# Router logits by expert, a later weight piece on ScalarE, and identity products on TensorE in one fused transformer block

## The chip, the cores and the metric

The kernel is one program on all 8 cores of one Trainium2 chip. The metric is device microseconds of the slowest core, the median of the runs. The cores don't talk to each other: each computes 256 of the 2048 output tokens.

## The reference

One transformer block with adaptive layer norm, in float32, on 4 sequences of 512 tokens, width 512. Cut to what matters:

```
sa, ca, ga, sb, cb, gb = (silu(c) @ wmod) in six rows       # ga, gb kept away from zero
h = layernorm(x) * (1 + ca) + sa
x = x + ga * attention(h)            # 16 heads of 32, rotary, causal, output projection
h = layernorm(x) * (1 + cb) + sb     # "the second norm"
logits = h @ Wr                                             # 512 x 8: the router
weights = zone rule on sigmoid(logits / temperature), fall back to the two best, normalise
gate, up = h @ Wg[e], h @ Wu[e]      # 8 experts of 512, all of them for every token
gate, up += (h @ Ga[e]) @ Gb[e], (h @ Ua[e]) @ Ub[e]        # low rank 64, experts 0 and 1
out_e = (silu(gate) * up) @ Wd[e]  (+ low rank, experts 0 and 1)
x = x + gb * sum_e weights[:, e] * out_e
```

## The kernel before, in words

Each core takes one half of one sequence's queries (every second token, 256 of them in two tiles of 128), and all 512 tokens as keys. Every float32 product is made of three products of a rounded part and a rest (`three`, lines 1052 to 1054): high by high, high by rest, rest by high. So each weight piece (128 x 1024, 512 KB) is loaded by SyncE into one of 6 raw slots (line 291 and others), rounded by ScalarE (`high(k)`, line 454) and the rest is computed by VectorE or GpSimd (`low(k)`, lines 662 and 356). The pieces that matter here are numbered 12 to 16: 12 is the low-rank factor of expert 0, 13 and 14 the second halves of its gate and up weights, 15 and 16 the first halves of expert 1's. `EARLY` is 16. All loads are issued from SyncE's queue in one fixed order, each waiting until the `low` of the piece 6 places before it has freed its slot.

Each engine has its own program, an order written out by hand; they meet in semaphores. Around the change the orders are these.

**TensorE.** The output projection (`project`) leaves the residual sums in two PSUM banks and signals `out_ready`. Then it transposes the normed tokens of tile 0, four 128 x 128 blocks (line 1332), each pair after its half of the norm; then those of tile 1; `h2t_ready` tells ScalarE. Then come the first factors of the low-rank products of experts 0 and 1 (`low_rank_high`, lines 1213 and 1214, 16 matmuls, and `low_rank_low`, line 1220, 8 matmuls; the first four can begin when half of the high parts of tile 1 is there, `h2_hi_dve`), the router logits (`logits(t)`: for each token tile, the tokens are the stationary operand and the 8 columns of the router the moving one, 12 matmuls of 128 x 8 per tile), then `gate_up` of expert 0 in two halves, the first half of expert 1's, and `down(0)`. `down(0)` begins when VectorE has the rest of the middle activations (`mid_lo_done`), and its last four matmuls (lines 1278 and 1279) wait for `lora_low(("down", 0))` of VectorE (line 797). From there on the stages of the 8 experts follow one another.

**ScalarE.** In the second norm: `deviation` of tile 0 (line 518), `high(14)`, `deviation` of tile 1, `high(15)`, then the modulation of the transposed tokens (line 616), four chunks of tile 0 and three of tile 1; two copies of the residual (line 620), a table load, the high parts of the low-rank factors (`lora_high`, lines 535 and 536), the router's exponential, `high(16)`, and on.

**VectorE.** In the second norm: residual sums, statistics, `second_norm(t)` (line 678); then `h2_high`, `h2_low` (lines 922 and 927) and one chunk of the modulation (line 690); `low(12)`, `low(13)`; then `lora_low` of expert 0 (line 797), `low(14)`, `lora_low` of expert 1, `low(15)`, `router_logits` (it waits for `lg_ready`, line 956 copies the logits from PSUM), `router_distance`, `low(16)`, `router_zone`, three more `low`, and then per half expert `gate_times_up` (line 806), `mid_low` (line 811), the `low` of the pieces whose slots are free, and in between the rest of the router in small steps; in the third of them `lora_low(("down", 0))`.

Of the kernel before, what the change touches and what calls it, by code (L numbers as in the profile page):

```python
# [118 lines left out]
def adaln_program(nc, dram, out):  # L119
    with ExitStack() as ctx:  # L120
# [56 lines left out]
        sd, rstd, eps, spare = sb("sd", [P, NT]), sb("rstd", [P, NT]), sb("eps", [P, 1]), sb("spare", [P, 1])  # L177
        mx = sb("mx", [P, NQ, HG])

        z_blocks, zinv = (flat_rope[:, n * D:n * D + Q] for n in (2, 3))  # L180
# [40 lines left out]
            sem(n) for n in ("o_hi_done", "o_lo_done", "out_ready", "x2_done"))  # L221
        own_kept, h2t_ready, h2_act, h2_dve, h2_hi_dve, h2_lo_done, lg_ready = (
            sem(n) for n in ("own_kept", "h2t_ready", "h2_act", "h2_dve", "h2_hi_dve", "h2_lo_done", "lg_ready"))
        r_act, r_dve, g_step = sem("r_act"), sem("r_dve"), sem("g_step")
# [53 lines left out]
        with nc.Block() as block:  # L278
# [167 lines left out]
            def _(act):  # L446
# [158 lines left out]
                for t in range(NQ):  # L605
                    deviation(NT + t + 1, slice(t, t + 1))
                    high(EARLY - 2 + t)

# [13 lines left out]
                for e in range(NL):  # L622
                    lora_high(("ag", e))
                act.wait_ge(r_dve, R_Z)
                nc.scalar.activation(ra[:, :], ra[:, :], ACT.Exp, scale=-1.0).then_inc(r_act, 1)
# [20 lines left out]
            def _(dve):  # L646
# [3 lines left out]
                def step(ins):  # L650

                    steps[0] += 1
                    ins.then_inc(r_dve, 1)
                    dve.wait_ge(r_dve, steps[0])
# [297 lines left out]
                def router_logits():  # L952

                    step(V.reciprocal(rtemp[:, :], temp_in))
                    dve.wait_ge(lg_ready, NQ)
                    step(V.tensor_copy(rb[:, :], ps[:, BD, 0:NQ * NE]))
                    step(V.tensor_scalar(ra[:, :], rb[:, :], rtemp[:, 0:1], None, ALU.mult))
                    assert steps[0] == R_Z
# [87 lines left out]
            def _(pe):  # L1046
# [26 lines left out]
                def transposes(t):  # L1073
                    pe.wait_ge(xn_done, t + 1)
                    for c in range(NC):
                        last = nc.tensor.transpose(ps[:, BS + c, t * P:(t + 1) * P], x[:, t, c * P:(c + 1) * P], ident)  # L1076
                        if t == NT - 1:
                            last.then_inc(lnt_ready, 1)

                def qk_tile(g):  # L1080

# [115 lines left out]

                def logits(t):

                    pe.wait_ge(wr_lo_done, 1)  # L1200
                    tok = slice(t * P, (t + 1) * P)
                    three(ps[:, BD, t * NE:(t + 1) * NE],
                          [(h2_hi[:, c, tok], h2_lo[:, c, tok], wr_hi[:, c * NE:(c + 1) * NE], wr_lo[:, c * NE:(c + 1) * NE])
                           for c in range(NC)]).then_inc(lg_ready, 1)

# [17 lines left out]
                def gate_up(e, half):  # L1223
                    n = 2 * e + half
                    for m, (name, bk, read, ready) in enumerate((("g", BG, silu_done, g_ready), ("u", BU, mid_done, u_ready))):
# [7 lines left out]
                        for f in range(2):  # L1233
# [4 lines left out]
                            if e < NL:  # L1238
# [5 lines left out]
                                mm(dst, hi(("gub", e))[:, o_:o_ + P], factors, start=False, stop=False)  # L1244
                                last = mm(dst, lo(("gub", e))[:, o_:o_ + P], factors, start=False, stop=True)
                        last.then_inc(ready, 1)

# [78 lines left out]
                for t in range(NQ):  # L1326
                    project(t, [NC - 1]).then_inc(out_ready, 1)
                for t in range(NQ):
                    for c in range(NC):
                        if c % 2 == 0:  # L1330
                            pe.wait_ge(xn_done, NT + 2 * t + c // 2 + 1)
                        last = nc.tensor.transpose(normed(t, c), xn2[:, t, c * P:(c + 1) * P], ident)
                    last.then_inc(h2t_ready, 1)

                for e in range(NL):
# [3 lines left out]
                for e in range(NL):  # L1339
                    low_rank_low(("ag", e), ("ag", e), slice(0, F), h2_lo)  # L1340
                for t in range(NQ):
                    logits(t)
                for stage in ffn_stages()[NL:]:
# [85 lines left out]
```

## Time and profile before

| | us |
|---|---|
| median of 2 runs | 280.48 (279.89 and 281.07) |
| profiled execution, its time | 281.6 |
| its span on the slowest core (core 2) | 280.0 |
| spans of the 8 cores | 272.4 to 280.0 |

The time is that of the slowest core, and 1.6 us of the profiled execution lie outside its span. The profiled execution is 1.1 us over the median. TensorE is busy for 86% of the span, VectorE for 67%, ScalarE for 50%, GpSimd for 21%. A line with an L is a line of the kernel; PE, PEld, DVE, ACT, POOL and SP are TensorE's matmuls, its weight loads, VectorE, ScalarE, GpSimd and SyncE. PEclk and "clock" are the TensorE clock that was granted, as a share of 2.4 GHz: in these rows it is 1.00 or 0.50 (1.2 GHz), and a value between is a stretch that holds some of each.

### The profile page before, as it was taken

Reading aid. Unit: us, or ns where it says so; the run is one execution under the profiler, and the core shown is the slowest. Engines: PE = TensorE matmul, PEld = TensorE weight load, DVE = VectorE, ACT = ScalarE, POOL = GpSimd, SP = SyncE. Lnnn points to the kernel's source line nnn. Section 1 sums busy time; section 2 is a strip of 40 time slices with the busy share of each in tenths; the row PEclk is TensorE's granted clock in tenths of the full one; section 3 lists DMA queues with packets and bytes.
Section 4 is the critical chain, followed back from the end, with each engine's and each line's share of the span. In section 5 each row is a group of like instructions: output and inputs, shape, how many; then the busy total and the mean of one; then the engine's idle time right before and its main releaser. Section 6 shows DMA issues by size and latency. Waiting matters only on the chain.

```text
span 280.0 us, 5241 instructions; the slowest of 8 cores (272.4 to 280.0 us)
## 1 busy us (share of the span) xinstructions
PE 240.0 (86%) x1724; PEld 211.0 (75%) x1724; DVE 188.5 (67%) x304; ACT 139.8 (50%) x234; POOL 59.2 (21%) x43
## 2 busy tenths in 40 slices
PE   0073998699996998379999899999999999999994
PEld 0063787487675776169999699898998989999982
DVE  1397699599793534776877788587966766673255
ACT  2263773367577467762845437553646534641200
POOL 5066354744566533300000000000000000000000
PEclk9995799799999589857999999999999999999999
DMA  5999777979959740406485464686466557000001
GB/s 124 249 312 298 271 229 194 335 177 240 264 141 302 288 141 11 150 10 218 163 248 192 152 214 164 243 287 218 135 245 209 167 164 273 19 0 2 0 0 75
DMA packets 16298, 49.88 MB, mean 178 GB/s; under 512 B 1808, under 2 KB 3088, under 8 KB 16272
## 3 DMA queue, kind: packets, MB, share of 16 engines
q1 hardware_dynamic: 16272, 49.55, 56.9%
q8 instruction: 14, 0.23, 0.3%
q14 instruction: 12, 0.10, 0.1%
HBM read 45.88 MB, written 3.67 MB: 177 GB/s over the span
## 4 chain that ended last, share of the span: by engine, by line
PE 55%; DMA 15%; DVE 13%; issue 7%; ACT 5%; SPq 2%; POOL 1%; DVEq 1%; ACTq 0%; POOLq 0%
PE ps L1052 15%; PE ps L1053 15%; PE ps L1054 15%; DMA stk<-qk_scratch 5%; DMA qk_scratch<-qkh 4%; DVE w_lo L662 4%; DMA hx<-qk_scratch 3%; DMA xv<-in_x 3%; PE ps L1122 2%; PE ps L1183 2%; SPq L309 1%; PE ps L1124 1%; PE ps L1213 1%; ACT probs L616 1%; PE ps L1214 1%
## 5 line engine op out<-in xcount | busy, mean ns | idle before, releaser
L1052 PE MATMUL ps<-hx,w_hi 128*128 128x256 f32 (+1 forms) x288 | 84.4, 293 | 4.2 <-DVE hx L699 4.2
L1053 PE MATMUL ps<-hx,w_hi 128*128 128x256 f32 (+1 forms) x288 | 83.7, 291 | 0.0
L1054 PE MATMUL ps<-hx,w_lo 128*128 128x256 f32 (+1 forms) x288 | 83.6, 290 | 0.0
L662 DVE TENSOR_TENSOR w_lo<-raw,w_hi 128x1024 fp32r<-128x1024 f32 x54 | 63.8, 1226 | 12.8 <-ACT w_hi L454 12.1
L454 ACT ACTIVATE w_hi<-raw 128x1024 fp32r<-128x1024 f32 (+1 forms) x62 | 61.0, 1032 | 10.2 <-PE ps L1054 6.5
L1052 PEld LDWEIGHTS ps<-hx,w_hi 128*128 128x128 f32 x288 | 55.2, 192 | 6.6 <-issue 5.6
L1053 PEld LDWEIGHTS ps<-hx,w_hi 128*128 128x128 f32 x288 | 55.4, 192 | 1.0
L1054 PEld LDWEIGHTS ps<-hx,w_lo 128*128 128x128 f32 x288 | 55.3, 192 | 0.9
L550 ACT ACTIVATE stk<-probs 128x512 fp32r<-128x512 f32 x16 | 10.1, 632 | 51.1 <-DVE probs L806 51.1
L1054 PE MATMUL ps<-w_hi,stk 128*128 128x512 f32 x72 | 28.5, 396 | 0.0
L1053 PE MATMUL ps<-w_lo,stk 128*128 128x512 f32 x64 | 25.3, 396 | 0.0
L1052 PE MATMUL ps<-w_hi,stk 128*128 128x512 f32 x64 | 25.3, 395 | 0.0
L811 DVE TENSOR_TENSOR stk<-probs,stk 128x512 fp32r<-128x512 f32 x16 | 11.1, 692 | 13.9 <-ACT stk L550 13.9
L356 POOL TENSOR_TENSOR w_lo<-raw,w_hi 128x1024 fp32r<-128x1024 f32 (+1 forms) x8 | 16.7, 2105 | 12.7 <-ACT w_hi L454 10.0
L806 DVE TENSOR_TENSOR probs<-rope,ps 128x512 f32<-128x512 f32 x16 | 11.0, 686 | 12.5 <-PE ps L1054 11.7
L509 ACT ACTIVATE probs<-ps 128x448 f32<-128x448 f32 (+1 forms) x24 | 12.3, 525 | 10.0 <-PE ps L1150 5.3
L1076 PE MATMUL ps<-tab,xv 128*128 128x128 f32 x16 | 3.6, 417 | 14.6 <-DVE xv L678 14.6
L1054 PEld LDWEIGHTS ps<-w_hi,stk 128*128 128x128 f32 x72 | 13.5, 188 | 3.3
L1122 PE MATMUL ps<-stk 96*128 96x512 f32 (+1 forms) x24 | 11.2, 515 | 5.2 <-DMA stk<-qk_scratch 5.2
L723 DVE TENSOR_REDUCE mx<-ps 128x1 f32<-128x512 f32 x16 | 10.8, 688 | 7.1 <-PE ps L1124 6.9
L361 POOL TENSOR_TENSOR probs<-probs 128x256 f32<-128x256 f32 x12 | 10.6, 897 | 19.0 <-DVE probs L742 19.0
L1076 PEld LDWEIGHTS ps<-tab,xv 128*128 128x128 f32 x16 | 3.3, 227 | 14.6 <-issue 14.6
(186 smaller groups left out, 430.9 us busy)
## 6 DMA issues: line engine op xcount, KB each, us to landing
raw<-in_pieces SPq DMA_DIRECT2D x72, 512.0 KB, 5.0
qk_scratch<-qkh SPq DMA_DIRECT2D x8, 384.0 KB, 6.4
stk<-qk_scratch SPq DMA_DIRECT2D x6, 256.0 KB, 6.1
stk<-qk_scratch SPq DMA_DIRECT2D x3, 384.0 KB, 5.1
xv<-in_x SPq DMA_DIRECT2D x4, 256.0 KB, 5.3
trig<-in_trig SPq DMA_DIRECT2D x1, 768.0 KB, 10.4
stk<-qk_scratch SPq DMA_DIRECT2D x6, 128.0 KB, 5.8
hx<-qk_scratch SPq DMA_DIRECT2D x2, 256.0 KB, 7.9
```

The source lines that it names most:

```text
L356: nc.gpsimd.tensor_tensor(*split_low(pool, k)).then_inc(lo_pool, 1)
L361: nc.gpsimd.tensor_tensor(mod_sum[:, m % 4, 0, :], mod_sum[:, m % 4, 0, :], mod_sum[:, m % 4, 1, :], ALU.add)\
L454: nc.scalar.activation(w_hi[:, k % NSLOT, 0:width(k)], raw[:, PLACE[WEIGHTS[k]] % NRAW, 0:width(k)], ACT.Copy).then_inc(hi_done, 1)
L509: nc.scalar.activation(probs[:, (u // 3) % 2, u % 3, 0:seen], ps[:, BT + u % 2, 0:seen], ACT.Exp, scale=SCALE)\
L662: V.tensor_tensor(*split_low(dve, k)).then_inc(lo_dve, 1)
L723: last = V.tensor_reduce(mx[:, 1, j:j + 1], ps[:, BS + u, :], AX.X, ALU.max, negate=True)
L806: V.tensor_tensor(mid[:, n % 2, :], sg[:, n % 2, :], ps[:, BU + n % 2, :], ALU.mult).then_inc(mid_done, 1)
L811: V.tensor_tensor(mid_lo[:, e % 2, 2 * c:2 * c + 2, :].rearrange("p f q -> p (f q)"), mid[:, n % 2, :], mid_hi[:, e % 2, 2 * c:2 * c + 2, ...
L1052: mm(out_ap, l_hi, r_hi, start=start and n == 0, stop=False)
L1053: mm(out_ap, l_hi, r_lo, start=False, stop=False)
L1054: last = mm(out_ap, l_lo, r_hi, start=False, stop=stop and n == len(parts) - 1)
L1122: mm(ps[:, BS + u, c0:c0 + keys], stk_of(g)[0:KHL, j, S + t * P:S + (t + 1) * P], stk_of(g)[0:KHL, j, 0:keys], start=True, stop=False)
```

## The change

Three edits.

- **Router logits by expert.** The weights of the router become the stationary operand (8 columns) and all 256 tokens the moving one: 12 matmuls instead of 24, into 8 rows of PSUM. ScalarE copies these rows to SBUF (`lge`), and TensorE transposes them back, two small transposes, after the first 14 matmuls of `gate_up` of expert 0. `router_logits` reads them from the next bank.
- **ScalarE's tokens ahead of a weight piece.** `high(15)` moves from ahead of the modulation of the tokens to behind `lora_high`, ahead of the copy of the logits. `high(14)` stays.
- **Identity products.** TensorE multiplies the 128 x 128 float32 identity by itself, 10 times ahead of the transposes of tile 0, 7 times ahead of those of tile 1 and 4 times behind them. Nobody reads the results.

```diff
@@ scalar
                 for t in range(NQ):
                     deviation(NT + t + 1, slice(t, t + 1))
-                    high(EARLY - 2 + t)
+                    if t == 0:
+                        high(EARLY - 2)
...
                 for e in range(NL):
                     lora_high(("ag", e))
+                high(EARLY - 1)
+                act.wait_ge(lge_ready, 1)
+                nc.scalar.activation(lge[:, :], ps[0:NE, BD, 0:Q], ACT.Copy).then_inc(lge_done, 1)
                 act.wait_ge(r_dve, R_Z)
@@ vector
                     dve.wait_ge(lg_ready, NQ)
-                    step(V.tensor_copy(rb[:, :], ps[:, BD, 0:NQ * NE]))
+                    step(V.tensor_copy(rb[:, :], ps[:, BD + 1, 0:NQ * NE]))
@@ tensor
+                def keep_busy(bank, n):
+
+                    for _ in range(n):
+                        mm(ps[:, bank, 0:P], ident, ident, start=True, stop=True)
...
-                def logits(t):
+                def logits_by_expert():
 
                     pe.wait_ge(wr_lo_done, 1)
-                    tok = slice(t * P, (t + 1) * P)
-                    three(ps[:, BD, t * NE:(t + 1) * NE],
-                          [(h2_hi[:, c, tok], h2_lo[:, c, tok], wr_hi[:, c * NE:(c + 1) * NE], wr_lo[:, c * NE:(c + 1) * NE])
-                           for c in range(NC)]).then_inc(lg_ready, 1)
+                    three(ps[0:NE, BD, 0:Q],
+                          [(wr_hi[:, c * NE:(c + 1) * NE], wr_lo[:, c * NE:(c + 1) * NE], h2_hi[:, c, :], h2_lo[:, c, :])
+                           for c in range(NC)]).then_inc(lge_ready, 1)
+
+                def logits_by_token():
+
+                    pe.wait_ge(lge_done, 1)
+                    for t in range(NQ):
+                        nc.tensor.transpose(ps[:, BD + 1, t * NE:(t + 1) * NE], lge[:, t * P:(t + 1) * P], ident[0:NE, 0:NE])\
+                          .then_inc(lg_ready, 1)
...
+                            if n == 0 and m == 0 and f == 0:
+                                logits_by_token()
...
-                for t in range(NQ):
+                for t, pause in enumerate((10, 7)):
+                    keep_busy(BV, pause)
                     for c in range(NC):
                         if c % 2 == 0:
                             pe.wait_ge(xn_done, NT + 2 * t + c // 2 + 1)
                         last = nc.tensor.transpose(normed(t, c), xn2[:, t, c * P:(c + 1) * P], ident)
                     last.then_inc(h2t_ready, 1)
+                keep_busy(BV, 4)
...
-                for t in range(NQ):
-                    logits(t)
+                logits_by_expert()
```

## Rows read from the trace of the kernel before

**Rows 1.** The page, part 2: TensorE's granted clock in 40 equal slices.

```profile
PEclk9995799799999589857999999999999999999999
```

**Rows 2.** The cores: the span and mean granted clock of the second slowest.

```profile
core 7: 276.1 us, clock 0.944
```

**Rows 3.** Stretches of core 2: busy us and count of each engine, clock, DMA.

```profile
113.50:116.30 2.80, 0.04 (x1) 0.00 (x0) 2.49 (x7) 2.17 (x3) 1.55 (x1) 1.00 0.14 40
...
122.00:127.20 5.20, 5.07 (x24) 5.11 (x25) 3.26 (x4) 3.17 (x6) 0.00 (x0) 0.50 0.28 76
127.20:129.90 2.70, 2.70 (x27) 2.70 (x26) 2.12 (x4) 1.14 (x4) 0.00 (x0) 1.00 0.75 246
130.60:134.00 3.40, 3.40 (x19) 3.40 (x18) 2.42 (x8) 1.18 (x2) 0.00 (x0) 0.50 0.59 183
134.00:151.00 17.00, 17.00 (x146) 17.00 (x146) 12.95 (x25) 10.90 (x17) 0.00 (x0) 1.00 0.64 212
160.00:280.00 120.00, 115.97 (x820) 107.68 (x818) 79.19 (x97) 49.68 (x63) 0.00 (x0) 1.00 0.41 141
```

**Rows 4.** Core 2's instructions in order of time, second norm: start, us, what.

```profile
116.34 0.99 PE L1332 MATMUL ps<-tab,rope 128*128 128x128 f32 x4 [2.80 <-DVE rope L678]
...
117.63 0.29 ACT L518 ACTIVATE sd<-mv,eps 128x1 f32<-128x1 f32 x1 [1.50 <-DVE mv L670]
117.83 1.04 ACT L454 ACTIVATE w_hi<-raw 128x1024 fp32r<-128x1024 f32 x1
...
118.78 2.23 ACT L616 ACTIVATE probs<-ps,modT 128x128 f32<-128x128 f32 x6
...
118.99 1.11 PE L1332 MATMUL ps<-tab,rope 128*128 128x128 f32 x4 [1.66 <-DVE rope L678]
...
119.67 0.29 DVE L922 CAST hx<-probs 128x256 fp32r<-128x256 f32 x1 [0.37 <-ACT probs L616]
...
122.13 0.55 PE L1213 MATMUL ps<-hx,w_hi 128*128 128x256 f32 x1 [2.03 <-DVE hx L922]
```

**Rows 5.** Core 2 in order of time, low-rank factors and VectorE; then a page group.

```profile
126.83 0.38 ACT L535 ACTIVATE stk<-ps 64x256 fp32r<-64x256 f32 x1 [2.00 <-PE ps L1220]
...
127.70 0.86 DVE L797 TENSOR_TENSOR stk<-ps,stk 64x256 fp32r<-64x256 f32 x2 [1.83 <-ACT stk L536]
...
149.12 0.69 DVE L811 TENSOR_TENSOR stk<-probs,stk 128x512 fp32r<-128x512 f32 x1 [0.83 <-ACT stk L550]
...
158.97 0.43 DVE L797 TENSOR_TENSOR stk<-ps,stk 64x256 fp32r<-64x256 f32 x1
...
L662 DVE TENSOR_TENSOR w_lo<-raw,w_hi 128x1024 fp32r<-128x1024 f32 x54 | 63.8, 1226 | 12.8 <-ACT w_hi L454 12.1
```

**Rows 6.** Core 2, TensorE in the down projection of expert 0, in order of time.

```profile
151.29 0.28 PE L1213 MATMUL ps<-stk,w_hi 128*128 128x256 f32 x1
...
158.06 0.40 PE L1054 MATMUL ps<-w_hi,stk 128*128 128x512 f32 x1
159.54 0.47 PE L1278 MATMUL ps<-w_hi,stk 128*128 128x512 f32 x1 [1.08 <-DVE stk L797]
```

**Rows 7.** Core 6, the same place: an instruction, and three stretches in the columns of rows 3.

```profile
151.25 0.51 PE L1278 MATMUL ps<-w_hi,stk 128*128 128x512 f32 x1 [2.09 <-DVE stk L797]
...
120.00:148.80 28.80, 28.09 (x218) 26.84 (x217) 22.34 (x50) 13.54 (x20) 0.00 (x0) 1.00 0.71 217
149.00:151.20 2.20, 0.16 (x1) 0.00 (x0) 1.28 (x4) 1.98 (x4) 0.00 (x0) 1.00 0.03 11
151.50:154.90 3.40, 3.40 (x14) 3.06 (x14) 2.81 (x7) 2.27 (x3) 0.00 (x0) 0.51 0.41 137
```

**Rows 8.** Core 2, float32 matmuls that are no transposes: two groups, one count.

```profile
18.93 0.58 PE L1062 MATMUL ps<-ones,probs 128*128 128x1 f32 x4 [0.77 <-POOL probs L361]
...
66.53 1.02 PE L1070 MATMUL ps<-probs,ones 128*128 128x256 f32 x4
...
L1070 PE MATMUL ps<-probs,ones x8: 377/379/454, 66.5 to 68.7; 128*128 128x256 f32 x8
```

More of the change, by code:

```diff
@@ L178, in adaln_program @@
         mx = sb("mx", [P, NQ, HG])
+        lge = sb("lge", [NE, Q])
         z_blocks, zinv = (flat_rope[:, n * D:n * D + Q] for n in (2, 3))
@@ L221, in adaln_program @@
             sem(n) for n in ("o_hi_done", "o_lo_done", "out_ready", "x2_done"))
-        own_kept, h2t_ready, h2_act, h2_dve, h2_hi_dve, h2_lo_done, lg_ready = (
-            sem(n) for n in ("own_kept", "h2t_ready", "h2_act", "h2_dve", "h2_hi_dve", "h2_lo_done", "lg_ready"))
+        own_kept, h2t_ready, h2_act, h2_dve, h2_hi_dve, h2_lo_done, lge_ready, lge_done, lg_ready = (
+            sem(n) for n in ("own_kept", "h2t_ready", "h2_act", "h2_dve", "h2_hi_dve", "h2_lo_done", "lge_ready", "lge_done", "lg_ready"))
         r_act, r_dve, g_step = sem("r_act"), sem("r_dve"), sem("g_step")
```

## The prediction

> **What bounds the kernel now.** I read the page's clock row first, then the cores, then stretches of the slowest core around the change, then its instructions there in order of time, and last the same place on another core.
>
> The clock row shows one dip late in attention, at 91 to 98 us, and another at the second norm; after it TensorE runs at full clock to the end [rows 1]. Core 2 ends the kernel at 280.0, 3.9 us behind the next one, core 7 [rows 2]; the time is read from core 2. The norm has pauses: TensorE is idle from 113.5 to 116.3 at clock 1.00 [rows 3]. The clock is then 0.50 for the whole low-rank block, 122.0 to 127.2, and 1.00 for the logits at 127.2 to 129.9. Right behind those, whose moving operand has 8 columns, it is 0.50 again, 130.6 to 134.0 [rows 3]. So the change aims at three visible losses: pauses, low-rank products at half clock, and half clock behind thin logits.
>
> Who pays for them? VectorE waits 1.83 us for the first low-rank factors, and starts on them at 127.70 [rows 5]. From there to 158.97 no row of VectorE waits for TensorE: it waits only a few tenths at a time for ScalarE, as the 0.83 in front of L811, and its queue is otherwise full. TensorE is *ahead* of it: it finishes the down projection's 24th wide matmul at about 158.3 and then waits for VectorE's L797; L1278 starts at 159.54 after 1.08 us of wait [rows 6]. From 160 to 280 us TensorE has no wait that counts and clock 1.00 [rows 3]. So the set of facts to keep: **up to L1278 VectorE's queue sets the time, behind it TensorE's.** A microsecond saved on TensorE between 127 and 159 is worth nothing; one saved ahead of 127.70 is worth one as long as VectorE can take it.
>
> **ScalarE's tokens.** The deviation of tile 1 ends at 117.92 (117.63 + 0.29), the piece then holds ScalarE and the tokens start at 118.78: six, 0.37 each, in 2.23 [rows 4]. Without the piece they start 0.86 earlier. VectorE gives back a little: its second half of the norm ends near 119.3, and L922, which waited 0.37 for ScalarE, starts at 119.67 [rows 4]. The second L922 waited as well. Between these the chain to `h2_low` of tile 1 comes forward by 0.7: that is 0.86 less a tenth or two for the transposes of tile 1, which end at 120.10 (118.99 + 1.11) whatever ScalarE does. Bounds 0.4 and 0.86; I take 0.7. The moved piece costs ScalarE its 1.04 us behind `lora_high`, where it has nothing queued but the router; its rest is due on VectorE 3.0 us after the first factors (two L797 pairs of 0.86 and a `low` of 1.23 [rows 5]), and ScalarE needs 2.6 from there (four parts of 0.38, then the piece), so it is in time. Its slot is freed by the same `low(15)`, so SyncE's queue, which waits for that, moves with VectorE and not against it. Nothing of GpSimd's is passed.
>
> **Identity products.** The trace has no 128-column float32 product. Each such call is two records (L1070: 4 calls, 8 records), and a record starts (1.02 - 0.38)/3 = 0.213 us after the one before at 256 columns and (0.58 - 0.25)/3 = 0.11 at one column, both at full clock [rows 8]. 128 columns lie between: 0.11 if columns and weight load overlap, 0.16 if they add. I take 0.11, since at 256 columns the 0.213 leaves nothing for the load. Per product 0.22, bounds 0.22 and 0.32. Ten are 2.2 us in a pause of 2.80; seven are 1.5 from about 117.2, against the next transposes at 118.99, 1.66 of wait [rows 4]; four are 0.9 in the 2.03 ahead of L1213 [rows 4]. All fit with 0.1 to 1.1 to spare. With the upper price the first pause is overrun by 0.4 and the second by 0.5.
>
> The Trainium skill ("FP8 and Floating Point Precision", section TensorE Precision Notes) says that a true float32 product takes four passes through the array. If each pass were a record with a weight load of its own, ten products would take 4.4 us and overrun the first pause by 1.6; the rows have two records per call, so two passes share one, and the sum stays at 2.2.
>
> What they buy is that the clock may stay at 1.00 through the low-rank block. It was 1.00 throughout the first pause, and fell after it [rows 3]; with the products TensorE is at work for about three quarters of the norm. The block has 24 matmuls at about 0.213 each now (24 in 5.2 us) and would have them at 0.117 (146 in 17.0 us at clock 1.00) [rows 3]. They start 0.7 earlier, at 121.4, wait once more for the last `h2_high`, and the first factors (20 matmuls in) are ready near 124.2. ScalarE was idle for 2.00 us ahead of L535 [rows 5], and what it does before comes forward by the 0.7, so L535 moves from 126.83 to 124.3, 2.5 earlier. VectorE has its own `low(12)` and `low(13)` in front, so it can take the 0.7 of above and the 1.83 that it waited, no more: **L797 moves by at most 2.55 us, to 125.15** [rows 5]. That is the whole gain on VectorE.
>
> **Logits by expert.** 24 matmuls take 2.6 us at most (27 in 2.70); 12 of 256 columns at full clock take 1.4 [rows 3], and with them busy the half-clock stretch of 3.4 us goes, worth 1.7. Against that: ScalarE's copy (0.4), two small transposes, a wait of TensorE for ScalarE. TensorE would be at the transposes at about 127.5, when ScalarE (factors to 125.9, piece to 126.9, copy to 127.3) has just finished; VectorE asks for the logits 4.2 us behind its first L797 (two pairs of 0.86 and two `low` of 1.23 [rows 5]), at 129.3, so 1.4 us of cover behind the transposes. Queued behind ScalarE's new wait are the router's exponential and `high(16)`, both later. I cost all of it at nothing, and for the same reason the 2.9 us that TensorE gains here are worth nothing. If the cover on VectorE were gone, each tenth would count in full.
>
> **Where TensorE's lead goes.** TensorE leaves the low-rank block 2.6 earlier, then gains 1.2 and 1.7: it would reach the down projection 5.5 us earlier, at 145.8 instead of 151.29 [rows 6]. Its input, the rest behind L811, is ready at 149.12 + 0.69 - 2.55 = 147.3 [rows 5]: a new wait of 1.5. From there 7.0 us to the last wide matmul [rows 6], so 154.4, and L1278 at 159.54 - 2.55 = 156.99: a second wait of 2.6. What is late next is again VectorE's queue.
>
> That second wait has a price. Core 6 shows it already: it had no half clock behind its logits (1.00 from 120.0 to 148.8), it came to L1278 early, waited 2.09 for L797, and then ran at 0.51 from 151.5 to 154.9, where nothing covers it: 3.4 us at half, 1.7 lost [rows 7]. Core 2 with 1.08 of wait kept its clock [rows 3, 6]. With 2.6 the fall is as likely as not: bounds 0 and 1.7, I take half, 0.85. The first new wait, 1.5, is nearer to core 2's, and a fall there would only shorten the second wait.
>
> **Sum.** On the profiled execution 281.6 - 2.55 + 0.85 = 279.9. That execution is 1.1 over the median of the runs, so 280.48 - 1.7 = 278.8. Its own range is 277.9 (no fall) to 279.7 (full fall).
>
> **Rivals.**
>
> *The products don't hold the clock.* For it: nothing in the trace shows what such products count for, and the transposes alone at 116.3 and 119.0 didn't hold it. Against: with them TensorE is idle for 0.7 us at a time or less, and at L1278 the clock stayed through 1.08 [rows 6]. Then only the 0.7 of the tokens comes through, TensorE still gains 1.7 + 0.7 by dense logits, waits some 2.4 at L1278, and half of the 1.7 goes: no gain or 0.1 loss, range -0.7 to +1.0, at **280.4**. The Trainium skill ("TensorE: Matmul & The Clock Gate", Part 4: PE-mode transpose) says that a transpose doesn't count as busy the way a matmul does. The fall behind four transposes and an idle pause agrees, and if products of the identity counted no more than that, this rival would be the outcome.
>
> *The products overrun the pauses (slower).* At 0.43 each (both records at 0.213, as at half clock) ten take 4.3, the first transposes come 1.5 late, those of tile 1 about 2.6 late, and the four behind them another 1.7: the low-rank block starts at 124.4 instead of 122.13. If the clock isn't full there, that is +2.3 us on L797 and at the end: **282.8**. It decides from a product above 0.28 in the first pause. The one-column row at full clock speaks against it; only a clock that has already fallen makes the price.
>
> *The early dip is chance.* Core 2 is last because of its dip at 91 to 98 us [rows 1], in a stage that the change doesn't touch. If no core has it in the runs after, the next core ends at 276.1, 3.9 earlier [rows 2]: **274.9**. Against: the runs before lie within 1.2 us of each other.
>
> *The queue gives more or less than I think*: a gain of 3 to 3.5 if VectorE's small waits shrink too, or of under 0.7 if the logits come late. No single time.
>
> **How the numbers follow.** Forecast 0.58; the products don't hold 0.18; overrun 0.07; no dip 0.08; the rest 0.09. The range must hold the forecast's 277.9 to 279.7 with the scatter of the runs (0.6) on both sides and the first rival's 280.4 and what is above it to 281.2; downward I stop at 276.8, which leaves out the missing dip, and upward the overrun. 2% is 5.6 us, about what a measurement of this kernel tells from no change. Only the missing dip with the gain on top gets there: faster 0.08. Slower by as much needs an overrun twice as dear: 0.03. The same: 0.89.
>
> **What would show each step.** Right: clock 1.00 from the norm's first pause through the logits; the identity records 0.11 apart, transposes of both tiles at 116.3 and 119.0 as now (relative to the end of the projection); L616's first start 0.9 earlier; VectorE's wait ahead of L797 gone and L797 2.5 earlier; no VectorE wait at the copy of the logits; a wait of 1.5 ahead of the first L1213 of the down projection and of 2.6 ahead of L1278; on some cores a half-clock stretch behind it. Wrong: half clock at L1213; transposes late; VectorE waiting for the logits; TensorE's waits not grown, which would mean that VectorE wasn't the bound and the gain is nearer to 5; or a fall of the clock in a place not named here.

## The result and the profile after

| | before | after |
|---|---|---|
| median of the runs, us | 282.22 (10 runs, 279.17 to 283.91) | 277.72 (11 runs) |
| profiled execution, its time | 281.6 | 276.69 |
| its span on the slowest core | 280.0 (core 2) | 275.2 (core 7) |
| spans of the 8 cores | 272.4 to 280.0 | 269.9 to 275.2 |

The ratio is 0.9862, 95% 0.9815 to 0.991: 3.9 us faster, 2.5 to 5.2. The interval leaves out no change, but the gain is under the 2% from which a kernel is called faster, so the class is "the same". The time of before rose from 280.48 (2 runs) to 282.22 with more runs. Two runs of the changed kernel, 288.5 and 290.3, in which two cores had a mean clock of 0.87 to 0.89, are left out of the ratio and, like such runs of every kernel, of the means and typical cores of timed runs below; the ratios, but not those means, also leave out the runs over 1.5% above the fastest of their kernel. The prediction was 278.8, range 276.8 to 281.2, same at 0.89.

The page of the changed kernel, TensorE's clock in 40 slices. To be seen: the second norm, slices 17 to 19 at 8, 5 and 7 in [rows 1], now has 9, and so has all behind it but the last slice, 8.

```profile
PEclk9995799779999999999999999999999999999998
```

Core 7 of the changed kernel in order of time (start, us, engine, line, what, wait and who ended it). L1351, L1229 and L1236, L618, L802, L816 and L1296 are the lines 1332, 1213 and 1220, 616, 797, 811 and 1278 of before; L1088 is the identity product, L628 the copy of the logits, L1219 their transpose. The projection ends 2.27 us earlier here than on core 2 of before (111.27 against 113.54), so 2.27 is added to a time of this fence before it is compared with [rows 4 to 6].

```profile
110.87 0.39 PE L1059 MATMUL ps<-w_hi,stk 128*128 128x512 f32 x1
111.11 2.39 PE L1088 MATMUL ps<-tab 128*128 128x128 f32 x20
114.08 0.86 PE L1351 MATMUL ps<-tab,rope 128*128 128x128 f32 x4 [0.58 <-DVE rope L683]
114.78 1.73 PE L1088 MATMUL ps<-tab 128*128 128x128 f32 x14
115.58 1.49 ACT L618 ACTIVATE probs<-ps,modT 128x128 f32<-128x128 f32 x4
116.73 0.86 PE L1351 MATMUL ps<-tab,rope 128*128 128x128 f32 x4 [0.22 <-DVE rope L683]
117.43 1.06 PE L1088 MATMUL ps<-tab 128*128 128x128 f32 x8
119.04 0.36 PE L1229 MATMUL ps<-hx,w_hi 128*128 128x256 f32 x1 [0.55 <-DVE hx L927]
...
121.97 0.38 ACT L536 ACTIVATE stk<-ps 64x256 fp32r<-64x256 f32 x1 [0.34 <-PE ps L1236]
...
122.84 0.86 DVE L802 TENSOR_TENSOR stk<-ps,stk 64x256 fp32r<-64x256 f32 x2 [0.17 <-ACT stk L537]
...
124.64 0.37 ACT L628 ACTIVATE lge<-ps 8x256 f32<-8x256 f32 x1
...
125.31 0.29 PE L1219 MATMUL ps<-tab,lge 8*128 8x8 f32 x2
...
127.34 0.17 DVE L961 COPY rope<-ps 128x16 f32<-128x16 f32 x1 [0.17 <-DVE rtemp L959]
...
144.24 0.69 DVE L816 TENSOR_TENSOR stk<-probs,stk 128x512 fp32r<-128x512 f32 x1 [0.83 <-ACT stk L551]
...
145.30 0.36 PE L1229 MATMUL ps<-stk,w_hi 128*128 128x256 f32 x1 [1.37 <-DVE stk L816]
...
154.08 0.43 DVE L802 TENSOR_TENSOR stk<-ps,stk 64x256 fp32r<-64x256 f32 x1
...
154.66 0.47 PE L1296 MATMUL ps<-w_hi,stk 128*128 128x512 f32 x1 [2.12 <-DVE stk L802]
```

The products fill the pauses: TensorE's waits of 2.80, 1.66 and 2.03 [rows 4] are 0.58, 0.22 and 0.55, and both groups of transposes start when they did (114.08 and 116.73 plus 2.27: 116.35 and 119.00, against 116.34 and 118.99). VectorE's wait of 1.83 ahead of the first factors [rows 5] is 0.17. The two waits of TensorE that were forecast are both there, 1.37 and 2.12.

Stretches of core 7, in the columns of [rows 3]:

```profile
119.00:122.10 3.10, 3.06 (x24) 2.92 (x25) 2.69 (x4) 2.73 (x6) 0.00 (x0) 1.00 0.01 3
122.10:124.00 1.90, 1.90 (x19) 1.55 (x18) 1.69 (x4) 1.83 (x5) 0.00 (x0) 1.00 0.37 114
124.00:138.00 14.00, 14.00 (x120) 13.85 (x119) 11.13 (x23) 8.63 (x14) 0.00 (x0) 1.00 0.71 223
156.00:275.20 119.20, 115.09 (x815) 106.92 (x813) 78.31 (x96) 49.28 (x62) 0.00 (x0) 0.99 0.40 142
```

24 matmuls in 3.06 us instead of 5.07: the low-rank block, the logits and what follows them run at clock 1.00.

**Where the time went.** Core 2 of before against core 7 after is 280.05 - 275.16 = 4.9 us. The last projection matmul ends 2.27 earlier; from there to the end it is 166.51 against 163.89, 2.62 less. Only the second part lies behind the edited code. The four cores whose clock stays full to the last stage (1, 4, 6 and this one, 7) need 163.9 to 164.4 from there; on cores 0, 2, 3 and 5 it falls behind L1296, and they need 165.4 to 165.7. Core 0 of the changed kernel, the same matmul and the stretch behind it:

```profile
151.44 0.47 PE L1296 MATMUL ps<-w_hi,stk 128*128 128x512 f32 x1 [2.13 <-DVE stk L802]
```

```profile
152.00:155.40 3.40, 3.40 (x16) 3.21 (x15) 2.53 (x8) 2.21 (x3) 0.00 (x0) 0.52 0.46 158
```

The 2.27 ahead of the norm is another matter, and the table below keeps it apart.

### The profile page after: what moved, and what is told of

It reads as the page before. It is cut to its first block, busy times and chain, and to the rows that moved or that the text cites. A ratio compares the mean times of both kernels' runs of the same rounds, so it can differ in the third digit from the quotient of the medians.

```text
span 275.2 us, 5307 instructions; the slowest of 8 cores (269.9 to 275.2 us)
## 1 busy us (share of the span) xinstructions
PE 236.6 (86%) x1756; PEld 208.2 (76%) x1756; DVE 187.2 (68%) x304; ACT 140.0 (51%) x235; POOL 59.6 (22%) x43
## 4 chain that ended last, share of the span: by engine, by line
PE 56%; DVE 14%; DMA 11%; ACT 7%; issue 7%; POOL 2%; SPq 1%; DVEq 1%; ACTq 0%; POOLq 0%
PE ps L1057 16%; PE ps L1058 15%; PE ps L1059 15%; DMA stk<-qk_scratch 5%; DMA qk_scratch<-qkh 4%; DVE w_lo L667 3%; DMA xv<-in_x 3%; ACT w_hi L455 2%; ACT stk L490 1%; PE ps L1132 1%; PE ps L1067 1%; POOL probs L362 1%; PE ps L1193 1%; POOL qkh L381 1%; PE ps L1134 1%
## 5 line engine op out<-in xcount | busy, mean ns | idle before, releaser
L1057 PEld LDWEIGHTS ps<-hx,w_hi 128*128 128x128 f32 x288 | 54.5, 189 | 6.6 <-issue 5.6
L1058 PEld LDWEIGHTS ps<-hx,w_hi 128*128 128x128 f32 x288 | 54.7, 190 | 1.0
L1059 PEld LDWEIGHTS ps<-hx,w_lo 128*128 128x128 f32 x288 | 54.7, 190 | 0.9
L816 DVE TENSOR_TENSOR stk<-probs,stk 128x512 fp32r<-128x512 f32 x16 | 11.1, 693 | 13.9 <-ACT stk L551 13.9
L1132 PE MATMUL ps<-stk 96*128 96x512 f32 (+1 forms) x24 | 9.9, 458 | 5.6 <-DMA stk<-qk_scratch 5.6
L1058 PEld LDWEIGHTS ps<-w_lo,stk 128*128 128x128 f32 x64 | 12.0, 188 | 2.6
```

The lines of the kernel that those rows point to most:

```text
L816: V.tensor_tensor(mid_lo[:, e % 2, 2 * c:2 * c + 2, :].rearrange("p f q -> p (f q)"), mid[:, n % 2, :], mid_hi[:, e % 2, 2 * c:2 * c + 2, ...
L1057: mm(out_ap, l_hi, r_hi, start=start and n == 0, stop=False)
L1058: mm(out_ap, l_hi, r_lo, start=False, stop=False)
L1059: last = mm(out_ap, l_lo, r_hi, start=False, stop=stop and n == len(parts) - 1)
L1132: mm(ps[:, BS + u, c0:c0 + keys], stk_of(g)[0:KHL, j, S + t * P:S + (t + 1) * P], stk_of(g)[0:KHL, j, 0:keys], start=True, stop=False)
```

## The experiments

The slowest of eight cores is a noisy measure here, so the table has, beside the times, what each core's trace gives. **Stage** is the time from the end of the projection to the end of the core, worked out from each core's instructions in the profiled execution and averaged over the 8 cores; "fell" counts the cores whose clock falls right behind the four last matmuls of `down(0)`. **First** is the first low-rank matmul and **L1278** that line's first matmul, both in us from the end of the projection, typical core. The ratio compares with before on the same chip, as in the section on the result; the median is of all runs.

| kernel | first | L1278 | stage (fell) | median us | ratio, 95% |
|---|---|---|---|---|---|
| before | 8.6 | 45.2 to 46.0 | 166.54 (1) | 282.2 to 282.8 | 1 |
| the change | 7.8 | 43.4 | 164.76 (4) | 277.72 | 0.986, 0.982 to 0.991 |
| e5, the change again | 7.8 | 43.4 | 164.33 (2) | 279.72 | 0.985, 0.978 to 0.991 |
| e1, products alone | 8.6 | 44.3 | 165.05 (1) | 282.34 | 0.997, 0.991 to 1.004 |
| e2, order alone | 8.0 | 44.9 to 45.4 | 165.82 (0) | 281.28 | 0.998, 0.993 to 1.003 |
| e3, logits alone | 8.6 | 45.2 to 46.0 | 167.68 (7) | 281.97 | 1.000, 0.995 to 1.004 |
| e4, without products | 8.0 | 44.8 to 45.4 | 166.72 (5) | 283.17 | 0.998, 0.994 to 1.002 |
| e9, without the logits edit | 7.8 | 43.4 | 164.10 (1) | 280.95 | 0.995, 0.990 to 1.000 |
| e6, products in the last wait | 7.8 | 43.4 | 163.89 (0) | 280.82 | 0.982, 0.974 to 0.990 |
| e10, products doubled | 10.0 | 45.4 | 167.14 (6) | 281.97 | 1.004, 1.000 to 1.009 |
| e7, router steps later | 7.8 | 41.1 | 161.76 (0) | 278.11 | 0.985, 0.979 to 0.991 |
| e8, the same on before | 8.6 | 43.9 to 44.7 | 164.81 (0) | 281.22 | 0.993, 0.988 to 0.997 |
| e11, all router steps later | 7.8 | 39.3 to 39.5 | 161.70 (0) | 276.53 | 0.981, 0.973 to 0.988 |
| e12, e7 without the logits edit | 7.8 | 41.1 to 42.2 | 162.28 (0) | 278.43 | 0.987, 0.979 to 0.994 |

e1 to e4 ran on one chip, e5 to e8 on a second, e9 to e12 on a third. No ratio is clear of 2%: e5, e6, e7, e11 and e12 have intervals that reach beyond it, the others are the same. What the experiments show is read from the stage, one profiled execution of 8 cores each.

**e1: the identity products alone**, added to the kernel before.

```diff
-                for t in range(NQ):
+                for t, pause in enumerate((10, 7)):
+                    keep_busy(BV, pause)
...
                     last.then_inc(h2t_ready, 1)
+                keep_busy(BV, 4)
```

> The kernel before with the identity products alone. Theory (VectorE's queue sets the time up to L1278 of the down projection of expert 0, TensorE behind it; a fall of the clock behind the wait at L1278 costs 1.65 us): the low-rank block has clock 1.00, VectorE's 1.8 us of wait for the first factors goes and no more, end of the output projection to L1278 46.0 -> 44.2 us, to the end of the core 166.5 -> 164.7; the thin logits still bring half clock behind them, and it costs nothing. Rival (TensorE's own work in this stage counts, so the denser logits bring most of the gain): under 0.8 us off.

The low-rank block starts when it did and is one to two microseconds shorter (3.2 us from its start to the logits instead of 4.2 to 5.3), L1278 comes 1.7 earlier on a typical core (44.3 against 46.0) and the stage is 1.5 shorter. The products hold the clock. The old logits still lose it behind them, on all cores but core 1, and that core arrives early, waits, and is the one whose clock falls at L1278. The slowest core:

```profile
161.16 0.47 PE L1283 MATMUL ps<-w_hi,stk 128*128 128x512 f32 x1 [1.30 <-DVE stk L797]
```

**e2: ScalarE's order alone.**

```diff
-                    high(EARLY - 2 + t)
+                    if t == 0:
+                        high(EARLY - 2)
...
                     lora_high(("ag", e))
+                high(EARLY - 1)
```

> The kernel before with the weight piece 15 behind the low-rank factors on ScalarE, nothing else. Theory: the first low-rank matmul 0.8 us earlier (5.8 -> 5.0 us behind the first transpose), half clock there as before, L1278 0.8 us earlier, end of projection to end of core 166.5 -> 165.7. Rival (the piece is late for VectorE in its new place): VectorE waits about 1 us for it and nothing is gained.

Core 0 of e2, in order of time: the tokens start 1.49 us behind the first transpose, against 2.44 before, and the first low-rank matmul 5.21 behind it, against 5.79 [rows 4].

```profile
111.18 0.86 PE L1334 MATMUL ps<-tab,rope 128*128 128x128 f32 x4 [2.81 <-DVE rope L680]
...
112.67 1.49 ACT L617 ACTIVATE probs<-ps,modT 128x128 f32<-128x128 f32 x4
113.83 1.11 PE L1334 MATMUL ps<-tab,rope 128*128 128x128 f32 x4 [1.79 <-DVE rope L680]
...
116.39 0.55 PE L1215 MATMUL ps<-hx,w_hi 128*128 128x256 f32 x1 [1.44 <-DVE hx L924]
```

The order is worth 0.58 there and 0.72 of the stage. With the products it is 4.95 behind the first transpose: the transposes of tile 1 themselves take 0.86 at full clock instead of 1.11, and that gives the missing 0.25. The block is still at half clock: the tokens do nothing for the clock.

**e3: the logits by expert alone.** All of the change's edits to the logits, neither of the others.

```diff
-                for t in range(NQ):
-                    logits(t)
+                logits_by_expert()
```

> The kernel before with the router logits by expert alone. Theory: TensorE reaches the down projection of expert 0 up to 2.9 us earlier, waits there for VectorE and again 2 us or more at L1278; L1278 stays where it is (46.0 us behind the projection), and where the clock falls behind the wait the core loses 1.65 us: 166.5 (no fall) or 168.1 (fall), a fall on some cores; so the same or up to 0.6% slower. Rival: the gain is in the logits, 1.2 to 2.9 us faster.

The stage is 1.1 *longer*, as L1278 comes no earlier and the clock falls on 7 of 8 cores. What the half clock behind the thin logits cost is saved (on core 3 it is 1.00 from the logits to L1278), but TensorE only arrives earlier, 2.5 us at the down projection on the mean of the cores, at a place where it has to wait, and then pays for the wait. Core 3 of e3, the matmul and the stretch behind it:

```profile
152.78 0.47 PE L1294 MATMUL ps<-w_hi,stk 128*128 128x512 f32 x1 [2.10 <-DVE stk L800]
```

```profile
153.60:157.00 3.40, 3.40 (x17) 3.30 (x16) 2.42 (x9) 2.01 (x2) 0.00 (x0) 0.50 0.15 23
```

**e4: the change without the products.**

```diff
                 for t, pause in enumerate((10, 7)):
-                    keep_busy(BV, pause)
...
-                keep_busy(BV, 4)
```

> The changed kernel without its identity products. Theory: half clock in the low-rank block again, only the 0.8 us of ScalarE's order come through; end of projection to L1278 46.0 -> 45.2, with a wait of some 2 us there, and a fall behind it on some cores: 165.7 or 167.4 to the end, against 163.9 or 165.5 with the products. Rival (the products do nothing, order and logits keep the clock): as the changed kernel.

This is the rival in which the products don't hold the clock, made on purpose. Clock of core 1 in the low-rank block, and behind L1296:

```profile
118.00:121.00 3.00, 3.00 (x16) 3.00 (x16) 2.81 (x3) 1.74 (x3) 0.00 (x0) 0.53 0.14 35
155.00:158.40 3.40, 3.40 (x16) 3.21 (x15) 2.53 (x8) 2.09 (x3) 0.00 (x0) 0.51 0.52 151
```

The stage is 166.72, 0.2 over before: the 0.7 of the order is eaten by the fall of the clock on 5 cores. So the products carry the gain of the change: 166.72 - 164.55 = 2.2 us, of the mean stage.

**e5: the change again**, unchanged, on another chip.

> The changed kernel, timed again in more rounds on one chip with the next three, with its 8 cores looked at one by one. Theory: end of projection to L1278 43.4 us on every core, to the end of the core 163.9 (clock kept) or 165.5 (clock fallen behind the wait), about half the cores each; so the median core is 1.8 us faster than before and the ratio of the times 0.990 to 0.997. The first measurement's 0.986 holds 1 to 2 us more than the stages around the change lost; by this theory they are the chance of half-clock stretches in attention on the slowest core and don't come again. Rival: they do come again (ratio at or under 0.987), and there is a gain outside these stages.

The stage repeats: 164.33, L1278 at 43.4. This time the clock falls on cores 5 and 7 only, where half the cores were expected. The ratio, 0.985, is not in the 0.990 to 0.997 that I expected; it is on the rival's side of the line (0.987), by which there would be a gain outside these stages. But it rests on three of the six runs. The mean of all six, 279.6, is 2.3 us under that of before on the same chip, 281.9, with about 1 us of scatter, and the stage gives 2.2; more on this below. Here the part ahead of the norm shows itself. The cores of e5, span and mean clock, and a stretch of core 0 in attention:

```profile
core 0: 281.3 us, clock 0.970
core 1: 280.4 us, clock 0.951
core 2: 275.1 us, clock 0.984
```

```profile
101.00:111.00 10.00, 9.77 (x73) 7.79 (x66) 2.20 (x6) 5.69 (x13) 1.23 (x1) 0.50 0.31 107
```

Cores 0 and 1 have 10 us at half clock ahead of the norm; their projection ends at 117.3 and 116.5, on the other six cores at 105.2 to 111.2. In all else they are like the others: their stage is 163.9.

**e6: nine identity products in the wait ahead of L1296.**

```diff
                     if e < NL:
+                        if e == 0:
+                            keep_busy(BV, 9)
                         pe.wait_ge(lora_lo_done, LORA[key] + 1)
```

> The changed kernel with nine more identity products ahead of the wait for L1278. They compute nothing that is used. Theory: they fill 2.0 of the 2.6 us, nothing is delayed, L1278 stays at 43.4 us behind the projection, the clock is kept on all 8 cores, each of them ends 163.9 behind the projection, median core 0.8 us faster than the changed kernel. Rival (the fall has another cause than the idle wait): half the cores still end at 165.5.

Core 7 of e6: the wait is filled, and the clock behind it stays.

```profile
156.53 0.40 PE L1059 MATMUL ps<-w_hi,stk 128*128 128x512 f32 x1
156.77 2.17 PE L1088 MATMUL ps<-tab 128*128 128x128 f32 x18
159.04 0.47 PE L1298 MATMUL ps<-w_hi,stk 128*128 128x512 f32 x1
```

```profile
158.00:162.00 4.00, 3.90 (x30) 3.57 (x29) 3.66 (x7) 3.51 (x4) 0.00 (x0) 1.00 0.16 39
```

All 8 cores keep the clock, and the stage is 163.85 to 163.94 on every one. L1298 comes when L1296 did. So the idle gap, not the work behind it, is what loses 1.65 us, and filling it is worth what the falls cost: 0.4 to 0.9 of the mean stage. The timed ratio can't tell that from e5.

**e7: the router's steps later**, in the changed kernel. `router_best(1)` and `router_fallback()` move from between VectorE's first halves to the third, behind `lora_low(("down", 0))`.

```diff
-                    if n < 2:
-                        router_best(n)
-                    if n == 1:
-                        router_fallback()
+                    if n == 0:
+                        router_best(0)
                     if n == 2:
+                        router_best(1)
+                        router_fallback()
                         router_join()
```

> The changed kernel with the second router_best and the router's fallback (11 small steps of VectorE, 3.2 us) moved from ahead of the low-rank factors of the down projection of expert 0 to behind them. Theory (VectorE's queue sets L1278): the 2.6 us wait of TensorE at L1278 goes, L1278 at 41.0 us behind the projection instead of 43.4, no fall; what comes behind is TensorE's, so 161.5 to the end of each core, or up to 1 us more if VectorE is late again in the next stage. Rival (L1278 waits for something else, or VectorE's queue is late at once again): no gain, 163.9 or more.

The wait at L1296 is gone on all cores, with no other edit to TensorE. Core 0:

```profile
149.72 0.40 PE L1059 MATMUL ps<-w_hi,stk 128*128 128x512 f32 x1
149.96 0.40 PE L1296 MATMUL ps<-w_hi,stk 128*128 128x512 f32 x1
```

L1296 comes 2.3 us earlier and the stage is 161.7 to 161.8 on every core: 2.1 less than the change with its clock kept. So VectorE's queue did set the time up to this point: taken out of it there, the router's steps shorten the kernel until TensorE has no wait left at that place.

**e8: the same move in the kernel before.**

> The kernel before with the same move of the router steps and nothing of the change. Theory: only the wait of 1.1 us that L1278 has there goes, 46.0 -> 44.9 us behind the projection, 166.5 -> 165.4 to the end; the move alone is worth less than half of what it is worth behind the change, since TensorE is not ahead. Rival: as much as in the changed kernel, 2.4 us.

The stage is 164.81, 1.7 less than before, with the half clock in the low-rank block and behind the logits still there. I had expected 1.1, and less than half of what the move is worth behind the change; it is 2.1 there with the clock kept, so this missed. L1278 comes 1.4 earlier on the mean of the cores, where its wait before was 1.1, and no core falls, which was 0.2 of the mean before. What the change adds to it is 164.81 - 161.76 = 3.05; what it adds to the kernel before is 2.0. With VectorE's queue shortened the change is worth a microsecond more.

**e9: the change with the old logits**, that is, order and products.

> The kernel before with ScalarE's order and the identity products of the change, and the logits as they were. Theory: the logits by expert only make TensorE wait; without them L1278 stays at 43.4 us behind the projection, the wait there is 1.0 us or less (half clock comes back behind the thin logits and costs nothing), so the clock is kept there: 163.9 to the end on all 8 cores, where the changed kernel has 165.5 on half of them. Rival (the three edits only work together, VectorE then waits for something of TensorE's): L1278 0.5 to 1.5 us later than 43.4.

Core 0, the matmul at L1278 and the stretches from the low-rank block on:

```profile
151.89 0.47 PE L1285 MATMUL ps<-w_hi,stk 128*128 128x512 f32 x1 [1.47 <-DVE stk L799]
```

```profile
121.90:125.30 3.40, 3.40 (x18) 3.40 (x18) 2.83 (x7) 0.12 (x1) 0.00 (x0) 0.50 0.76 251
125.30:151.00 25.70, 25.12 (x191) 23.67 (x190) 19.01 (x43) 14.45 (x22) 0.00 (x0) 1.00 0.64 211
```

The stage is 163.9 on 7 of 8 cores, the best that the change reaches: the logits edit gains nothing. Cores 3 and 6 had no half clock behind the logits and arrive early; core 3 is the one that fell. I had expected a wait of at most 1.0 and no fall; it was 1.3 to 1.5, and 2.1 on those two. The timed ratio, 0.995, is worse than the change's, but the median core over all cores and timed runs is 274.25 us in e9 and in e5, and the mean time is 2.1 us under before's in e9 and 2.3 in e5.

**e10: the products doubled**, 20, 14 and 8.

> The changed kernel with 20, 14 and 8 identity products for 10, 7 and 4. Theory (a product is 0.22 us): 4.4 us in a pause of 2.8 puts the first transposes 1.6 us late, 3.1 in the second puts those of tile 1 late too, 1.8 in the third; the low-rank block starts 1.5 to 3 us later than in the changed kernel, and the end moves by the same, 165.4 to 166.9 (169 with a fall). Rival (a product takes less, or the transposes are not what the norm waits for): under 1 us later.

Core 5, in order of time:

```profile
115.29 4.63 PE L1088 MATMUL ps<-tab 128*128 128x128 f32 x40
119.75 0.60 PE L1351 MATMUL ps<-tab,rope 128*128 128x128 f32 x4
120.19 3.29 PE L1088 MATMUL ps<-tab 128*128 128x128 f32 x28
123.31 0.60 PE L1351 MATMUL ps<-tab,rope 128*128 128x128 f32 x4
123.75 1.95 PE L1088 MATMUL ps<-tab 128*128 128x128 f32 x16
125.45 0.37 PE L1229 MATMUL ps<-hx,w_hi 128*128 128x256 f32 x1
```

This prices the overrun: the first transposes come 1.5 late, the block 2.2 late, L1296 2.0 late, all at full clock. The end is 2.0 late on the two cores that keep the clock behind L1296; on the other six the fall comes on top. The number of products counts for as much as their being there. The difference between these groups and those of the change is the price of a record without the pipe's tail: 20 more in 4.63 - 2.39, so 0.112, and 14 more in 3.29 - 1.73, so 0.111.

**e11: the whole router behind the third half**, `router_best(0)` too.

> The changed kernel with both router_best and the fallback behind the low-rank factors of the down projection of expert 0. Theory: the wait of 1.4 us ahead of that projection goes too, L1278 at 39.6 us behind the output projection against 41.1 with the second one alone; VectorE then is 1 us late for the down projection of expert 1, so 161.0 to the end, between 160.3 and 161.8. Rival (VectorE has no room left in the next stage): 161.8 or more.

161.0 was expected, 161.7 came. The lowest median of all, 276.53, is this kernel's, but its interval overlaps those of the change. In the timed runs the median core needs 271.7 us, in e7 271.3, in e5 274.25, so both are better versions by the stage. L1296 is 1.8 earlier than in e7, but the gain is given back at the next expert's down projection, where TensorE now waits for VectorE. Core 0:

```profile
162.26 0.36 PE L1228 MATMUL ps<-stk,w_hi 128*128 128x256 f32 x1 [1.34 <-DVE stk L816]
```

**e12: e9 with e7's move.** Here VectorE is no longer late, so TensorE's half clock behind the old logits should be seen.

> The kernel with the router steps later, with the products and ScalarE's order, but the logits as they were before. Theory: with VectorE's queue eased TensorE's own time counts here, so what the logits by expert save, 2.9 us of TensorE, is now worth what is left of TensorE's lead, about 1.4 us: 163.1 to the end against 161.75 with them. Rival (the logits by expert are worth nothing here either): 161.8.

It is, but it is small: 162.28 against 161.76, 0.5 us where 1.3 was expected. Only 4 of the 8 cores (1 to 4) had the half clock behind the logits, and they need 162.5, the others 162.05. Most of it is still covered, by the wait of `down(0)` for VectorE, which is 1.4 us on core 0 in e7, 0.7 on core 0 here, and nothing on cores 1 to 4. So the logits edit has a value only once VectorE's queue ahead of L1278 is shorter, and a small one.

## Why the prediction held, point by point

The chain of causes was right, and so was the size of the stage. The time itself is in part luck: the forecast was a gain of 1.7, and 3.9 were measured. Had the working started from before's 282.22 and not from the 280.48 of two runs, it would have given 280.5 with a range of 278.5 to 282.9, and 277.72 lies outside that. What the forecast didn't have is the other part of the 3.9 us. With 2.27 added to the times of core 7:

- **Who bounds.** VectorE's queue up to L1278, TensorE's behind it: shown by e7 (steps out of VectorE's queue, 2.1 us off the end) and by e3 (TensorE faster, nothing gained).
- **ScalarE's tokens: 0.7 predicted, bounds 0.4 and 0.86.** The tokens start at 117.85 instead of 118.78; the low-rank block starts at 121.31, predicted 121.4. The order alone gives 0.58, the faster transposes 0.25.
- **The price of a product: 0.22 predicted.** Two records 0.111 to 0.112 apart (e10), so 0.22, the lower bound; all three pauses kept 0.2 to 0.6. The Trainium skill ("FP8 and Floating Point Precision", section TensorE Precision Notes) says that a true float32 product takes four passes. The trace shows two records for each call, which two passes in each would agree with; four passes of a record's price each, 4.4 us for ten, are excluded by the 2.39.
- **The clock is held: yes.** The low-rank block has 24 matmuls in 3.06 us at 1.00; e1 shows that the products do it, e2 and e4 that nothing else of the change does.
- **L797 at 125.15 at the earliest.** L802 starts at 122.84 + 2.27 = 125.11. The 0.7 and the 1.83 came through and no more.
- **Logits: no cost.** The copy is over at 125.01 and the transposes at 125.31 don't wait; VectorE asks at 127.34. Cover 1.7, predicted 1.4. That they gain nothing was right as well (e9). A third thing was not said: they bring TensorE to the wait earlier, and with it comes the fall behind L1278 (7 of 8 cores in e3 against 1 of 8 before; 6 of 16 in the change against 1 of 8 in e9, a difference that so few cores don't prove).
- **The waits.** Predicted 1.5 at the down projection and 2.6 at L1278, with `down(0)` at 147.3, its last wide matmul over at 154.4 and L1278 at 156.99. Measured 1.37 and 2.12, 147.57, 154.81 and 156.93. The second wait was forecast 0.5 too large, as TensorE was later than forecast: 0.27 at the start of `down(0)` and 0.14 more in it. The rest that `down(0)` waits for was written at 147.20 (144.24 + 0.69 + 2.27), as forecast; TensorE started 0.37 behind it, a step that the prediction put at nothing. And the 24th wide matmul of before ended at 158.46 (159.54 - 1.08), not at about 158.3, so `down(0)` takes 7.2 us and not 7.0.
- **The fall behind L1278: half of 1.7, 0.85.** It costs 1.65 where it occurs, and it occurred on 6 of 16 cores (change and e5): 0.62 on the mean.
- **The sum: -1.7.** The mean stage went from 166.54 to 164.76 and 164.33: -1.8 and -2.2. With the clock kept -2.62, predicted -2.55.

**Where it was off: the step from stage to kernel time.** The sum was set on one profiled execution and on the median of two runs. The timed kernel gained 3.9 us (2.5 to 5.2), the stage 2.0. In the profiled pair the rest lies ahead of the norm, in code that the change doesn't touch. I had a rival for it, that the early dip is chance, at 0.08, and argued against it with the 1.2 us between the two runs before. Over the 14 profiled executions, 14 of 112 cores had a stretch of 10 us or more at half clock that began between 88 and 102 us; their projection ended at 114.9 on average (111.2 to 117.4), that of the other 98 at 109.2 (104.9 to 114.5). 9 executions had such a core, and in 8 of these it was the slowest core. Stretches of core 2 before and core 7 after, late in attention, show the two kinds:

```profile
90.00:99.00 9.00, 9.00 (x54) 6.69 (x56) 5.61 (x13) 4.16 (x8) 3.81 (x4) 0.50 0.68 269
```

```profile
90.00:99.00 9.00, 7.61 (x103) 5.92 (x104) 6.46 (x13) 6.25 (x16) 7.49 (x6) 1.00 0.95 311
```

So core 2's 3.9 us over the next core was a draw that 9 of 14 executions make somewhere, with the change's edits and without (e5 has two such cores, the first execution of the change none). Averaged over cores and timed runs this falls away: the median core went from 276.4 to 274.25 in e5 on the same chip, -2.2, which is the stage's gain. That the change also makes the dips rarer is not shown, and the timed runs speak against it. In each of the twelve experiments the mean time moved from before's by what the stage moved, within 1.3 us (e5: -2.3 against -2.2). Only the first measurement lies apart: nine runs with a mean of 277.2 against 281.9, -4.6, where the stage gives -1.8. In these the slowest core stood 2.7 us above the median one on average, in before 4.3 and in e5 3.8, and the median core, 272.9, was 1.3 us better than in e5. The six runs of e5 are few, and what sets the dips off wasn't tried, so the cause of the rest stays open; chance in those nine runs is the likeliest reading.

The rival of the overrun was refuted at 10, 7 and 4 and shown at twice as many (+2.24 us at the block, where it forecast +2.3 for the same 1.5 in the first pause). The rival in which the products don't hold the clock is e4, and its price was right: -0.7 to +1.0 on the stage predicted, +0.2 measured. (Its own sum, -0.7 + 0.85 on 280.48, gives 280.6, where the prediction wrote 280.4.)

## What to carry to other kernels

Before costing a faster engine, find whose queue is full up to the next meeting point: here 2.5 us saved on TensorE (e3) were worth nothing or less, since an early arrival becomes an idle gap, and behind a gap of 2.1 us the clock fell on 27 of 44 cores; router steps moved out of VectorE's queue gave 2.1. Work that nobody reads can hold the clock over pauses on the path, if its count is fitted to the pause: here 21 products gave 2.2 us of the mean stage, and 42 lost 2.6 of it again. And when the metric is the slowest of many cores, read a stage's gain on every core from a common anchor, and say beside it how much of the slowest core's time is a draw in another stage.

## What the runs showed of the hardware

- **A wait of 2.1 us ahead of work took the clock on some cores and not on others.** With 2.1 at L1278 it fell on 4, 2, 5, 6 and 7 of 8 cores in the change, e5, e4, e10 and e3, and on 3 of the 4 cores of before, e1 and e9 that had such a wait: 27 of 44. With a wait of 0.6 to 1.5 there, in before, e1, e2 and e9, it fell on none of 26. Identity products in the same gap kept it on all 8 (e6).
- **Half clock behind thin operands.** TensorE has no pause in the logits with 8 moving columns (27 matmuls in 2.70 us at 1.00 [rows 3]), and yet the clock is 0.50 for 3.4 us behind them on 7 of 8 cores before, 7 of 8 in e1, 6 of 8 in e9, all 8 in e2 and e8, and 4 of 8 in e12. With 256 moving tokens no core showed it.
- **Only two levels.** The granted clock in the records of all 14 profiled executions is 1.00 or 0.50, never between. The Trainium skill ("TensorE: Matmul & The Clock Gate", Part 1) says that once three cores of a die run dense matmuls a current limit takes the die to 13/16. Here all 8 cores do so for over 100 us, and the rows of these executions do not agree with it: 0.99 as the mean of 156 to 275 us on core 7, which has one stretch at 0.50 at its very end. Executions that were timed and not traced can't be judged by these rows.
